# The spread of segment breaks in the pass of maxima, as one bf16 product per batch

### What does this kernel compute?

```
best[n, :] = max over edges e with dst[e] == n of messages[src[e], :]
```

### What does the change do?

`steps` and the matrix of ones that multiplies it become bf16; the product still accumulates in fp32 PSUM. The ones are set by one more memset ahead of the pass. The keys are integers from 1 to 128, so that key times 2^100 is exact in bf16.

```diff
-        step = sb("step", [128, 128])
+        step, ones_b = sb("step", [128, 128]), sb("ones_b", [128, 128], BF16)
...
-        steps = sb("steps", [128, 2, K, 128])
+        steps = sb("steps", [128, 2, K, 128], BF16)
...
-                nc.tensor.matmul(break_p[:], core.ones[:], steps[:, j % 2, :, :].rearrange("p k e -> p (k e)"),
+                nc.tensor.matmul(break_p[:], ones_b[:], steps[:, j % 2, :, :].rearrange("p k e -> p (k e)"),
...
             v.memset(best[:], -FAR)
+            v.memset(ones_b[:], 1.0)
```

### What did one profiled run look like?

How to read it: one execution, slowest core, us unless ns; L and a number is a source line. 1 busy time by engine, 2 the same in 40 slices (tenths; PEclk the granted TensorE clock), 3 DMA queues, 4 the chain that set the end, 5 groups by cost and what they waited for, 6 DMA issues and landing times. The chain is left out here.

```text
span 9020.2 us, 116817 instructions
## 1 busy us (share of the span) xinstructions
PE 5291.9 (59%) x23086; PEld 3678.4 (41%) x23146; DVE 4606.1 (51%) x12553; ACT 2123.5 (24%) x6536; POOL 4310.4 (48%) x4372
## 2 busy tenths in 40 slices
PE   2726677374778556886685443835545455455644
PEld 0104223273455434775473343723333333333433
DVE  8954565533663335876524434345545455454542
ACT  1012555242443212443234211300000000000221
POOL 4737664032773243662346500437667377575013
PEclk6968888686778658997885555967777777677877
DMA  0111332112331222221001000223333333333012
GB/s 11 4 35 8 90 89 69 57 48 79 105 104 27 68 65 67 84 85 30 11 17 9 7 0 0 78 88 105 97 103 105 71 105 105 95 105 96 8 57 89
DMA packets 318791, 557.97 MB, mean 62 GB/s; under 512 B 111730, under 2 KB 206452, under 8 KB 318196
## 3 DMA queue, kind: packets, MB, share of 16 engines
q0 software_dynamic: 190848, 444.00, 18.9%
q1 hardware_dynamic: 127732, 111.69, 3.8%
HBM read 483.88 MB, written 69.69 MB: 61 GB/s over the span
## 5 line engine op out<-in xcount | busy, mean ns | idle before, releaser
L496 PE MATMUL l_edges_psum<-l_edges_rows,l_edges_pick 128*125 128x256 f32 (+1 forms) x4160 | 1500.4, 524 | 1100.7 <-issue 668.3
L496 PEld LDWEIGHTS l_edges_psum<-l_edges_rows,l_edges_pick 128*125 128x125 f32 x4160 | 1022.7, 258 | 1527.3 <-issue 1119.5
L522 DVE TENSOR_TENSOR l_conv_sums<-l_conv_sums,l_edges_psum 125x257 f32 (+1 forms) x1664 | 702.3, 422 | 914.7 <-issue 513.1
L459 POOL DMA_INDIRECT l_edges_rows<-l_rows,l_edges_index x832 | 789.4, 949 | 459.5 <-issue 231.9
L459 POOL DMA_INDIRECT l_edges_rows<-l_table_edges,l_edges_index x832 | 788.8, 948 | 355.5 <-issue 244.0
L522 DVE TENSOR_TENSOR l_sums<-l_sums,l_edges_psum 125x512 f32 (+1 forms) x832 | 460.2, 553 | 379.4 <-issue 317.1
L198 POOL DMA_INDIRECT src_groups_record_slots<-src_groups_rec_s,src_groups_slot_s x400 | 519.2, 1298 | 232.9 <-issue 117.1
L1785 POOL DMA_INDIRECT l_edges_rows<-l_messages,l_edges_index x416 | 415.3, 998 | 333.1 <-ACT l_edges_index L1797 215.0
L496 PE MATMUL l_edges_psum<-l_edges_scaled,l_edges_pick 128*125 128x512 f32 x832 | 434.3, 677 | 194.1 <-DVE l_edges_pick L512 162.7
L459 POOL DMA_INDIRECT l_edges_rows<-l_table_nodes,l_edges_index x416 | 394.7, 949 | 245.1 <-issue 123.1
L459 POOL DMA_INDIRECT l_edges_rows<-l_table_mid,l_edges_index x416 | 394.7, 949 | 233.4 <-issue 121.5
(11 more groups left out here) (948 smaller groups left out, 11179.9 us busy)
## 6 DMA issues: line engine op xcount, KB each, us to landing
l_edges_rows<-l_rows,l_edges_index POOLq DMA_INDIRECT x832, 2.7
l_edges_rows<-l_table_edges,l_edges_index POOLq DMA_INDIRECT x832, 2.8
l0f_e_w<-in_L_ffn_W SPq DMA_DIRECT2D x16, 512.0 KB, 9.9
l_edges_rows<-l_messages,l_edges_index POOLq DMA_INDIRECT x416, 2.7
l_edges_rows<-l_table_nodes,l_edges_index POOLq DMA_INDIRECT x416
l_edges_rows<-l_table_mid,l_edges_index POOLq DMA_INDIRECT x416, 2.8
src_groups_record_slots<-src_groups_rec_s,src_groups_slot_s POOLq DMA_INDIRECT x400, 2.6
l_rows<-l_norm_out_s SPq DMA_DIRECT2D x50, 125.0 KB
```

Of the source, the lines that this page charges most:

```text
L459: nc.gpsimd.indirect_dma_start(out=rows[:, j, k, 0:D], out_offset=None, in_=table, in_offset=bass.IndirectOffsetOnAxis(ap=index[:, j, k:k ...
L496: ins = nc.tensor.matmul(psum[0:TP, j % NP, k, 0:W], pick[:, j % 4, k, :], source, start=True, stop=True)
L522: v.tensor_tensor(total, total, psum[0:TP, j % NP, k, 0:W].unsqueeze(1), ALU.add)
```

### How long did it take before?

| | |
|---|---|
| time, median of 3 runs | 9032.87 us (9025.22 to 9044.38) |
| time of the profiled execution | 9021.96 us |
| its span | 9020.2 us |
| TensorE / VectorE / ScalarE / GpSimd busy, whole span | 59% / 51% / 24% / 48% |
| the loop of the pass of maxima | 3493 to 4130 us, 104 batches |
| mean granted TensorE clock, whole span | 0.751 |
| mean granted TensorE clock in the pass | 0.99 |

### What was expected?

The prediction took VectorE to bound the pass of maxima, with TensorE mostly waiting for it. From 9032.87 us it took 3 us of VectorE's waits, with under 1 us for added instructions: about 9030 us, range 9010 to 9050 us.

### Did it help?

About level: a run takes 0.19% more time than it did.

The changed kernel takes 9045.49 us (median of 22 runs, 9038.84 to 9064.14), the kernel before in the same comparison 9026.76 us (9023.65 to 9048.58). The ratio is 1.0019, with a 95% interval of 1.0012 to 1.0026: slower by 18.7 us, a small loss and a clear one. The profiled execution of the changed kernel has a span of 9044.0 us, 23.8 us more than the profiled one before.

The account below looks back on a forecast made before the run.

Parts of the forecast that it names:

- VectorE sets the pace: Pass of maxima: VectorE's busy time and issue gaps make 627.4 us of 637, its waits for TensorE only 9.6 us.
- The sum: Whole kernel: 9032.87 us less 3 us of VectorE's waits for TensorE, about 9030 us.
- The saving of TensorE time: Spread in the pass of maxima: one bf16 pass saves at least half of 117.3 us, some 60 to 90 us.
- it reappears as a wait for the accumulator: TensorE ahead of the picking product: the saved time lengthens its wait from 65.5 us to some 130 us or more.
- a little of the 9.6 us of VectorE's waits for TensorE would be won: VectorE in the pass of maxima: perhaps 3 us of its 9.6 us of waits for TensorE goes away.
- The other side: Pass of maxima: TensorE's clock falls to 0.90, adding about 0.3 us a batch, near 9060 us; chance of slower 0.10.
- the two other stretches of the kernel before: Elsewhere in the kernel: TensorE busy 76.96 and 68.50 us in 100, granted clocks 0.76 and 0.90 instead of 0.99.
- The starting point: Whole kernel before the change: 9032.87 us, the time from which the forecast took off 3 us.

### Why was the prediction wrong?

**The main cause.** The kernel became 18.7 us slower (ratio 1.0019, 1.0012 to 1.0026) because TensorE lost clock in the pass of maxima. That pass is a loop of 104 batches in which VectorE scans and merges, while TensorE spreads the segment breaks, turns the rows and picks the results into a single accumulator that VectorE must empty. With the spread cheaper TensorE stood longer before each set of picking products, its granted clock fell from 0.99 to 0.94 over the pass, in short stretches at 1.2 GHz, and a set of picking products that takes 2.73 us at the full clock took 4.99 us in one of them. VectorE, which sets the pace, then waited for it: 24.7 us in 19 batches where it had been 10.6 us in 4. The 14.1 us between them account for the 12.3 us by which 103 batches became longer. The runs show that it is TensorE's load and not bf16: with the eight transposes of the turn back done twice in the changed kernel the time was back at 1.0001 of the kernel before (0.9992 to 1.001) at a clock of 0.99, and with the all-fp32 kernel cut to a quarter of the spread it was 1.0019 (1.001 to 1.0028) at a clock of 0.95.

**That VectorE sets the pace** was right. It was read from the waits and not from the busy shares (TensorE 560.87 us of 637, VectorE 502.25), and after the change its presence test still waits for no product in 85 of 104 batches. The 637 us were taken for all 104 batches, 6.12 us each; the stretch holds 100 of the 104 presence tests, and a batch takes 642.0 / 103 = 6.23 us. The sum didn't depend on it.

**The saving of TensorE time,** forecast at 60 to 90 us, was sized rightly: 117.3 us for the fp32 spreads, and 104 products of 376 ns, 39 us, for the bf16 ones, some 78 us less. **That it reappears as a wait for the accumulator** was right in kind. The wait was forecast to grow from 65.5 us to 130 us or more and grew to 115.6 us in the same stretch.

**That a little of the 9.6 us of VectorE's waits for TensorE would be won, some 3 us,** failed. This was the step that gave the sum its sign. It left TensorE's clock at the 0.99 of before, and so took time off an engine that isn't the limit as worth zero or a little more. In the same stretch the 9.6 us grew to 22.7 us: 14.6 us for the presence products, where it had been 0.4, and 6.5 + 1.6 us ahead of the scan. The term that the sum lacked is a loss of 12.3 us over 103 batches.

**The other side was named, with a chance too small.** The clock was given as the strongest way to a slower end, at 0.10 for a loss over 0.2%. Its price was worked out for a clock of 0.90 and came to 0.3 us a batch, near 9060 us. The pass fell to 0.94 and lost 12.3 / 103 = 0.12 us a batch. In the changed kernel with half of the turn left out it fell to 0.87 and lost 39.2 / 103 = 0.38 us a batch. The price for 0.90 fits between the two, so the mechanism and its price were about right, and the fall was smaller than assumed. The mistake was to leave it out of the sum as an unlikely accident: TensorE was already idle ahead of the picking products in 91 of 104 batches, and more than half of the time saved there came back as idle time. The busy share by itself didn't tell how far the clock would fall: the two other stretches of the kernel before that the prediction took up were busy 76.96 and 68.50 us in 100 and had 0.76 and 0.90, the busier one the lower clock.

**The time itself** fell within the forecast range of 9010 to 9050 us, and the loss of 0.19% just within the 0.2% that was given the highest chance. That speaks little for the reasoning. The starting point was a median of three runs, 9032.87 us, 6.1 us above the median of 22 runs of the same kernel, and the direction was the wrong one.

The Trainium skill says, in "TensorE: Matmul & The Clock Gate" under "What's actually happening", that "the default state is throttled, and activity releases the throttle". The runs agree: the granted clock of the pass was 0.99 and 0.98 with work added back, and 0.87 with more taken away. The same page of the Trainium skill describes, under "A second HAM failure mode: psum-queue depth-cycling", another kernel, in bf16, in which short idle times between groups of matmuls make the clock swing between the two levels. The trace of this pass agrees in kind: the clock was 0.53 and then 0.50 behind a wait of 1.88 us for the emptied accumulator.

**What stays open.** Which wait brings the clock down isn't shown. In the changed kernel, between 3520 and 4122 us, 38 batches had a wait of 1.47 us or more ahead of the picking products, and in 12 of them the products then ran slow. The pass and what follows at once account for 13.1 of the 23.8 us by which the profiled execution is longer, and the medians differ by 18.7 us. The profiled execution has 1.9 us more ahead of the pass, where the change doesn't act, and 8.8 us more behind it, mostly in the fourth layer. No run was made to place these. In the two changed kernels with TensorE work added back, which keep everything that is bf16, the part behind took 1.7 us less and 3.5 us more than before, so the 8.8 us did not come with bf16 alone.

### What carries over to other kernels?

Before time is taken off TensorE in a loop that another engine paces, look at the granted clock of that loop and at what TensorE will do with the time. If it can only wait, and the clock is near full, the saving can be a loss, as it was here by 18.7 us. When a smaller product makes a kernel slower, put dummy work of about the same length back without undoing anything else; if both the time and the granted clock return, as they did here, the clock was the cause. Whether the cheaper product pays once VectorE's pace is raised was not tested.

### What did the runs show of the hardware that was not expected?

Redundant work was free, and leaving out work cost time. With the eight transposes of the turn back done twice the pass had TensorE busy 571.89 us of 637 at a clock of 0.99, and with half of the turn left out 481.87 us at 0.87 (both traces lack about half of the bf16 spread products, some 19 us); the 103 batches took 640.4 us with the more and 681.2 us with the less. One stretch at 1.2 GHz, behind a wait of TensorE of only 1.88 us, held VectorE up by 1.96 us in one batch, and with half of the turn left out VectorE waited for the presence products in 35 of 104 batches.
